# Two of three cross attentions of a decoder: groups of two sequences that alternate between the halves of the TensorE array

## The diff under test

Both `d_` and `h_` ("split") now take two sequences with both halves of their heads per group, in the order half 0, half 1, half 0, half 1. Scores are products over 64 rows in both; half 0 writes to one PSUM bank and half 1 to another, 256 columns of each. Four banks hold the scores of two groups, and the two ring banks of the stages before and after the groups are laid over two of them. The sums of `d_` are copied out every group (256 columns) and not every second (512). `b_` ("wide") keeps its products and their order.

```diff
-        r0, r1, s0, s1, t0, t1, v0, v1 = g.banks([cfg.name + n for n in ("r0", "r1", "s0", "s1", "t0", "t1", "v0", "v1")], ctx)
-        p_s, p_t, p_v, p_y = [s0, s1], [t0, t1], [v0, v1], t0
-        ring = Ring(g, cfg.name + "ring", [r0, r1])
+        p_s = ctx.enter_context(nc.psum_tensor(cfg.name + "s", [128, 4, BANK], F32))
+        t0, t1, v0, v1 = g.banks([cfg.name + n for n in ("t0", "t1", "v0", "v1")], ctx)
+        p_t, p_v, p_y = [t0, t1], [v0, v1], t0
+        ring = Ring(g, cfg.name + "ring", [p_s[:, 0, :], p_s[:, 2, :]])
...
-        SUM_GROUPS = 2 if kind == "paired" else 1
+        split = kind != "wide"
 
         def tile(n, k):
 
-            return (4 * (n // 2) + k, n % 2) if kind == "paired" else (2 * n + k // 2, k % 2)
+            return (2 * n + k % 2, k // 2) if split else (2 * n + k // 2, k % 2)
+
+        IN_TURN = (0, 2, 1, 3) if split else (0, 1, 2, 3)
+
+        def scores_of(n, k):
+
+            if split:
+                return p_s[:, 2 * (n % 2) + k // 2, k % 2 * 128:(k % 2 + 1) * 128]
+            return p_s[:, 2 * (n % 2) + 1, k * 128:(k + 1) * 128]
...
                 def score(n):
                     need(pe, ex_ready, n - 1)
-                    for k in range(4):
+                    for k in IN_TURN:
                         b, half = tile(n, k)
-                        to = p_s[n % 2][:, k * 128:(k + 1) * 128]
-                        if kind == "paired":
-                            r = slice(64 * half, 64 * half + 64)
-                            ins = pe.matmul(to, qk[r, b * 128:(b + 1) * 128], keysT[r, b * 128:(b + 1) * 128], start=True, stop=True)
-                        else:
-                            ins = pe.matmul(to, qk[:, (2 * b + half) * 128:(2 * b + half + 1) * 128], kT[:, b * 128:(b + 1) * 128], start=True, stop=True)
-                    ins.then_inc(s_done, 1)
+                        r = slice(64 * half, 64 * half + 64) if split else slice(0, 128)
+                        of_rows = b if kind == "paired" else 2 * b + half
+                        ins = pe.matmul(scores_of(n, k), qk[r, of_rows * 128:(of_rows + 1) * 128], kT[r, b * 128:(b + 1) * 128], start=True, stop=True)
+                        if k % 2:
+                            ins.then_inc(s_done, 1)
...
                 def weigh(n):
                     pe.wait_ge(probsT_ready, n + 1)
-                    need(pe, sum_ready, n // SUM_GROUPS - 1)
-                    bank = p_v[n // SUM_GROUPS % 2]
+                    need(pe, sum_ready, n - 1)
+                    bank = p_v[n % 2]
...
-                        for k in range(4):
+                        for k in IN_TURN:
                             b, half = tile(n, k)
-                            first = k * 128 if kind == "paired" else k // 2 * 128
+                            first = k % 2 * 128
                             ins = pe.matmul(bank[64 * half:64 * half + 64, first:first + 128], cols(keys, b, KW)[:, 0:DC],
                                             probsT[:, n % 2, k * 128:(k + 1) * 128], start=True, stop=True)
...
                 def sums_out(n):
-                    if n % SUM_GROUPS == SUM_GROUPS - 1:
-                        act.wait_ge(v_done, n + 1)
-                        i, width = n // SUM_GROUPS, 2 * SUM_GROUPS * sum_width
-                        act.activation(sumT[:, i * width:(i + 1) * width], p_v[i % 2][:, 0:width], ACT.Copy).then_inc(sum_ready, 1)
+                    act.wait_ge(v_done, n + 1)
+                    width = 2 * sum_width
+                    act.activation(sumT[:, n * width:(n + 1) * width], p_v[n % 2][:, 0:width], ACT.Copy).then_inc(sum_ready, 1)
...
                 def shifts(n):
-                    dve.wait_ge(s_done, n + 1)
-                    dve.tensor_reduce(max_neg[:, n % 2, :], p_s[n % 2][:, :].rearrange("p (h k) -> p h k", k=128), X_AXIS, ALU.max, negate=True).then_inc(max_ready, 1)
+                    dve.wait_ge(s_done, 2 * (n + 1))
+                    if split:
+                        scores = p_s[:, 2 * (n % 2):2 * (n % 2) + 2, 0:256].rearrange("p a (h k) -> p a h k", k=128)
+                        most = max_neg[:, n % 2, :].rearrange("p (a h) -> p a h", a=2)
+                    else:
+                        scores, most = p_s[:, 2 * (n % 2) + 1, :].rearrange("p (h k) -> p h k", k=128), max_neg[:, n % 2, :]
+                    dve.tensor_reduce(most, scores, X_AXIS, ALU.max, negate=True).then_inc(max_ready, 1)
```

More of the change, by code:

```diff
@@ L1401, in _ @@
                         weigh(n - LAG - 1)
-                pe.wait_ge(sum_ready, GROUPS // SUM_GROUPS)
+                pe.wait_ge(sum_ready, GROUPS)
                 for c in range(OC):
@@ L1440, in exps @@
                     for k in range(4):
-                        ins = act.activation(probs[:, n % RING, k * 128:(k + 1) * 128], p_s[n % 2][:, k * 128:(k + 1) * 128], ACT.Exp,
+                        ins = act.activation(probs[:, n % RING, k * 128:(k + 1) * 128], scores_of(n, k), ACT.Exp,
                                              bias=shift[:, n % 2, k:k + 1], scale=cfg.scale, accum_out=sums[:, n % 2, k:k + 1])
```

## The computation

```python
def _mha(x, y, ...):                      # H=16 heads, D=32; d_: y is the context (64 wide), causal=False
    xn = _ln(x, lnx_g, lnx_b)
    yn = _ln(y, lny_g, lny_b)
    q = jnp.einsum('bsc,hcd->bhsd', xn, wq)
    k = jnp.einsum('btc,hcd->bhtd', yn, wk)
    v = jnp.einsum('btc,hcd->bhtd', yn, wv)
    a = jax.nn.softmax(jnp.einsum('bhsd,bhtd->bhst', q, k) * D ** (-0.5), axis=-1)
    ...
    o = jnp.einsum('bhst,bhtd->bhsd', a, v)
    x_out = x + o @ li1_w + li1_b
    ...

def _L1_xattn_ref(q, k, v, Wq, bq, Wk, bk, Wv, bv, Wo, bo):      # h_: 16 heads of 8, context 64 wide
    qh = (q @ Wq + bq).reshape(B, LQ, HEADS, D_K).transpose(0, 2, 1, 3)
    kh = (k @ Wk + bk).reshape(B, LKV, HEADS, D_K).transpose(0, 2, 1, 3)
    vh = (v @ Wv + bv).reshape(B, LKV, HEADS, D_K).transpose(0, 2, 1, 3)
    scores = jnp.einsum('bhqd,bhkd->bhqk', qh, kh) * scale
    attn = jax.nn.softmax(scores, axis=-1)
    out = jnp.einsum('bhqk,bhkd->bhqd', attn, vh)
    return out.transpose(0, 2, 1, 3).reshape(B, LQ, D_MODEL) @ Wo + bo
```

## Baseline

| what (slowest core, core 2, unless noted) | value |
|---|---|
| profiled execution | 1649.79 us, span 1648.0 us |
| spans of the 8 cores | 1629.5 to 1648.0 us |
| TensorE / ScalarE / VectorE busy over the span | 89% / 67% / 66% |
| `d_`: first scores to last ones | 1307.2 to 1355.1 us |
| `d_`: granted TensorE clock 1314 to 1322, 1322 to 1330, 1330 to 1370 us | 0.50, 0.66, 0.81 |
| `h_`: first scores to last ones | 1560.5 to 1592.8 us |
| `h_`: granted clock 1558 to 1566, 1566 to 1606 us | 0.57, 1.00 |
| `h_`, steady: from one group to the next | 2.11 us (copies of sums start 1572.23, 1574.35, 1576.46) |
| busy TensorE 1330 to 1354 (`d_`), 1574 to 1590 (`h_`) | all of it |

### One profiled run, no edit

One profiled execution on the slowest core, in us unless ns is written; L12 is line 12 of the kernel. 1 busy time (PEld: TensorE's weight loads), 2 busy tenths in 40 slices (PEclk: granted clock), 3 DMA queues, 4 the chain that ended last, 5 costly groups with the idle time before them and its releaser, 6 DMA issues. The chain is left out here.

```text
span 1648.0 us, 60095 instructions; the slowest of 8 cores (1629.5 to 1648.0 us)
## 1 busy us (share of the span) xinstructions
PE 1461.6 (89%) x23220; PEld 1152.1 (70%) x23220; DVE 1081.9 (66%) x2632; ACT 1106.1 (67%) x5218; POOL 933.6 (57%) x1399
## 2 busy tenths in 40 slices
PE   5789999999999999999999999998497796997693
PEld 4567777777777777777777777776274484887472
DVE  4567777777777777777777777776453342435455
ACT  3678888888888888888888888887163352333362
POOL 1456777767777677776777767777332132332030
PEclk8999999999999999999999999999698677898796
DMA  7000000000000000000000000001203500000000
GB/s 174 8 6 8 9 6 12 9 9 9 7 11 10 8 9 7 10 9 8 10 7 10 9 8 9 8 7 31 62 1 111 163 1 1 1 1 1 1 1 7
DMA packets 31818, 32.07 MB, mean 19 GB/s; under 512 B 6512, under 2 KB 26928, under 8 KB 31024
## 3 DMA queue, kind: packets, MB, share of 16 engines
q1 hardware_dynamic: 31536, 28.23, 6.4%
HBM read 23.76 MB, written 0.26 MB: 15 GB/s over the span
## 5 line engine op out<-in xcount | busy, mean ns | idle before, releaser
L531 ACT ACTIVATE room<-a_s,a_shift 128x129 f32<-128x129 f32 (+1 forms) x2048 | 666.1, 360 | 25.5 <-DVE a_shift L635 25.4
L488 POOL TENSOR_TENSOR room<-room,a_rden 128x516 f32<-128x516 f32 (+1 forms) x512 | 416.8, 835 | 319.4 <-DVE a_rden L641 319.4
L531 ACT ACTIVATION_READ_ACCUMULATOR room<-a_s,a_shift 128x1 f32 x2048 | 462.4, 226 | 0.0
L634 DVE TENSOR_REDUCE a_shift<-a_s 128x4 f32<-128x516 f32 x256 | 178.1, 696 | 194.7 <-PE a_s L831 179.5
L546 ACT ACTIVATE room<-a_pt 128x512 f32<-128x512 f32 (+1 forms) x257 | 153.1, 596 | 188.9 <-PE a_pt L864 187.5
L831 PE MATMUL a_s<-a_keys_queries 64*64 64x128 f32 (+1 forms) x8192 | 226.5, 249 | 0.0
L498 POOL TENSOR_TENSOR a_oT_l<-room,a_oT_h 128x256 fp32r<-128x256 f32 x256 | 187.3, 732 | 20.5
L831 PEld LDWEIGHTS a_s<-a_keys_queries 64*64 64x64 f32 x8192 | 197.9, 135 | 0.0
L762 PE MATMUL a_work<-a_xT_h,a_wq_h 128*128 128x256 f32 x508 | 170.5, 336 | 9.7 <-DVE a_keys_queries L608 8.3
L608 DVE TENSOR_TENSOR a_keys_queries<-a_work,a_bq 128x512 f32<-128x512 f32 x254 | 172.8, 680 | 8.2 <-PE a_work L762 1.8
L876 PE MATMUL a_po<-room,a_v 128*64 128x256 f32 x1024 | 167.5, 405 | 5.2 <-DVE a_v L621 3.2
(11 more groups left out here) (449 smaller groups left out, 3149.5 us busy)
## 6 DMA issues: line engine op xcount, KB each, us to landing
a_early_v<-a_v SPq DMA_DIRECT2D x64, 64.0 KB, 2.0
a_x<-x SPq DMA_DIRECT2D x16, 128.0 KB, 2.4
w_f_w<-L_ffn_w1T SPq DMA_DIRECT2D x1, 2048.0 KB, 10.1
w_f_w<-L_ffn_w3T SPq DMA_DIRECT2D x1, 2048.0 KB, 16.4
w_g_keys<-L_attn_keys SPq DMA_DIRECT2D x1, 2048.0 KB, 9.8
nx_all<-L_attn_WqT SPq DMA_DIRECT2D x1, 1536.0 KB, 12.1
room<-L_xattn_a_li_w SPq DMA_DIRECT2D x5, 256.0 KB, 6.0
nx_all<-L_attn_WqT SPq DMA_DIRECT2D x2, 256.0 KB, 7.4
```

The source lines that it names most:

```text
L488: ins = pool.tensor_tensor(tiles, tiles, rden[:, u % 2, seg:seg + 4].rearrange("p (h a) -> p h a", a=1).broadcast_to([128, 4, width]), ALU ...
L531: ins = act.activation(probs[:, u % P_RING, to:to + width], s[:, first:first + width], ACT.Exp, bias=shift[:, par, seg:seg + 1], accum_out ...
L634: dve.tensor_reduce(by_slot(0), score_tiles(u, LATE_SINK, L_W), X_AXIS, ALU.max, negate=True).then_inc(shift_ready, 1)
```

## On the chip

The kernel now needs 1.3% less time.

The kernel went from 1649.3 us (median of 6 runs, those made beside the changed kernel among them) to 1630.3 us (median of 6, 1629.64 to 1631.34): a ratio of 0.9872 with a 95% interval of 0.9841 to 0.9903, 19.0 us less. The profiled execution took 1630.81 us, its slowest core a span of 1629.0 us (the cores 1623.9 to 1629.0).

The account below looks back on a forecast made before the run. TensorE was taken to bound both stages, with ScalarE next and setting the third; 16 us saved in the second and 4 to 5 in the third, about 20 off 1648.6, gave 1629 us, between 1620 and 1638.

Parts of the forecast that it names:

- TensorE is the limit of both stages: Second and third cross attention: TensorE never idle in the steady part, a group taking 3.16 us at clock 0.81 and 2.11 at full.
- The weighing costs what the third stage already paid: Second cross attention: weighing falls to the third's 0.58 us a group at full clock, from 0.97.
- The scores fall to half: Scores of both stages: two array halves about halve the step, to 0.5 us a group; TensorE then needs about 1.65.
- ScalarE is next and sets the third stage at 1.82 us: Third cross attention: ScalarE's own work is 1.78 us a group, so a group goes from 2.11 to about 1.82.
- The third stage saves 4 to 5 us: Third cross attention: 16 groups, each from 2.11 to about 1.82 us, save 4 to 5 us.
- The second stage saves 16 us: Second cross attention: a group takes 2.05 us instead of 3.16 at clock 0.81; taken as 1.0 us x 16.
- Nothing else moves: Rest of the kernel: the first cross attention doesn't move, and the sum holds only the second and third stages' savings.
- the rival: Second stage and after: denser array gets a lower clock, eating the weighing's gain; kernel near 1652 us; no separate chance given.
- Neighbours must be in different halves: Scores and weighing of both stages: the gain comes from neighbouring products sitting in different halves of the array.

## Review

### Why the prediction was right, and where a step of it missed

The main cause: the array's two 64-row halves (scores) and two 64-column halves (weighing) work at the same time once a group holds products for both, as each group of the changed kernel does. In the second cross attention at a granted clock of 0.81 the scores of a group went from 1.28 to 0.75 us and the weighing from 1.20 to 0.68, a group from 3.16 to 2.11, and the stage on the slowest core from 56.3 to 37.4 us; the kernel went from 1649.3 to 1630.3 us. That it is the overlap was shown by taking it away: with half 1's products made to wait for half 0's, and all else of the change kept, a group took 3.28 us instead of 1.82 at full clock, and 5.68 at half clock, where the kernel before took 4.94. Part of that is the waits themselves, but in that run the weight loads of one half's four instructions took 0.52 us, as long as those of both halves' eight in the changed kernel.

**TensorE is the limit of both stages, the second and the third cross attention: right.** It had no idle time before, and of all engines' work only its own got shorter; it is still without idle time in the steady part.

**The weighing costs what the third stage already paid, 0.58 us at full clock: right.** 0.59 was measured in the third at full clock, and 0.68 in the second at 0.81.

**The scores fall to half, 0.5 us at full clock: right mechanism, mis-sized term.** They take 0.65. The prediction halved the whole step, and a part of about 0.2 us of it doesn't halve. In the third stage the eight instructions had taken 0.89 us with transposes of the same 128-row shape behind them, and the transposes' loads began before the scores' had ended (1573.83 against 1572.94 + 0.97). In the second, with a 64-row shape and transposes of another shape behind them, they had taken 1.09 us at full clock: 0.20 more. Half of 0.89 is 0.45, and with that 0.20 it is the 0.65 that both stages now take. In the changed third stage the loads of the eight instructions take 0.52 us instead of 0.97, and those of the transposes begin 0.12 us after they end. The Trainium skill, "TensorEngine Tiling (Array Packing)", section Key Properties, says that changing the tiling mode drains the array; the 0.12 us gap agrees with it, and so do the 0.17 us that the loads idle at each other change of shape. With 0.58 us for the transposes instead of 0.55, TensorE needs 1.82 us a group at full clock and not 1.65. At 0.81 the miss was smaller, 2.11 us measured and 2.05 forecast, by luck: the prediction took every time to go with the clock, 1 / 0.81 = 1.23, while groups took 1.16 to 1.17 times as long at 0.81 as at full clock (2.11 and 1.82 after, 3.16 and 2.69 before).

**ScalarE is next and sets the third stage at 1.82 us: the number was right, the reason not.** A group takes 1.82 us, but because TensorE needs that. ScalarE's work happens to be as long, so this number was luck. With the row sums of the exponentials taken out, ScalarE was idle for about 0.4 us a group, the group stayed at 1.82 us and the kernel took 1618.3 us against 1617.3.

**The third stage saves 4 to 5 us: mis-sized.** It saved 2.7 on the slowest core. 16 x 0.29 is 4.6, but that counts every group as a steady one and leaves out the clock at the stage's start. In the old form 4.3 us of the stage ran at half the clock, in the changed one 11.2 us (1544.4 to 1555.6), and only then the full clock came. Put back alone to its old form, the third stage took 38.5 us instead of 35.6, 2.9 us, again with 4.1 us at half the clock instead of 10.9. Where the changed form spent 7.4 us there it took 34.3 us, 4.1 less than the old form. All sixteen cores with the old form had the short stretch and all cores with the new one a longer one, so it comes with the change; why is not shown.

**The second stage saves 16 us: right in size, and the slowest core got more by its clock.** Two cores at 0.81 with the same 10.2 us at half the clock took 54.7 us (core 3 before) and 39.3 us (core 0 after), 15.4 less. The slowest core saved 18.9, because its time at half the clock fell from 13.7 to 3.4 us as well, which wasn't forecast. Core 0 saved only 10.9: it had had the full clock there before and was at 0.81 in the run after.

**Nothing else moves: wrong, by 3.7 us.** The unchanged stages between the two attentions took 200.7 us instead of 197.0 on the slowest core. On every core that was granted 0.81 in the profiled executions, before and after, the 0.81 ended at 1428 to 1430 us. The second stage ended 19.8 us earlier, so more of the unchanged work fell ahead of that moment: 62.1 us of it ran at 0.81 instead of 45.6, and 46.8 at half the clock instead of 43.4, about 4 us by the estimate from the group times. On another chip a core of the changed kernel that had no 0.81 took 190.8 us for the same stages, beside 192.0 on a core of the kernel before that had none. The prediction named a rival, a denser array that is granted a lower clock through the second stage and what follows. The second stage spent less time at half the clock with the change (3.4 to 10.2 us instead of 10.2 or 13.7), the third more (above). In the stages between, the rival isn't what was seen: the 0.81 began at 1268 us, ahead of the first changed product, and lasted no longer than before. What starts and ends it isn't shown. So the forecast of 1629 against 1630.3 us measured owes part of its closeness to luck, errors that cancel: 2.9 us too little in the second stage, about 1.8 too much in the third, 3.7 given back and 1.1 won at the two ends that weren't in the sum.

**Neighbours must be in different halves: too strict.** The prediction took from the change that products of the two halves have to alternate. With half 0 twice and then half 1 twice the group took 1.84 us at full clock, the scores 0.66, and the kernel 0.9894 of the time of before (0.985 to 0.9939), overlapping with the changed kernel's 0.9865 (0.9844 to 0.9886). The Trainium skill, "TensorE: Matmul & The Clock Gate", Part 3, The mechanism, says that the engine looks ahead in its queue and pulls a load forward when it targets other rows of the array; that the loads of a half's scores aren't held up behind two products of the other half agrees with it. The trace shows more than loads that move ahead: with half 0 twice and then half 1 twice the scores' products themselves start in pairs 13 ns apart.

### What to carry to other kernels

If products need only 64 rows or 64 output columns of the array, put both halves' work between two waits of the same engine; the order among them didn't matter for four products, having both there did. Count such a step at half its time plus what a change of shape costs, here 0.89 / 2 + 0.20 = 0.65 us (the 0.20 from the same step in a 64-row shape, 1.09 - 0.89), and look whether the new shape differs from that of the step behind it: between scores and transposes of one shape there was no such cost. When work moves forward in time, look what clock it moves into: 3.7 of 19 us were lost in stages that nobody had touched. And when a kernel's time is that of its slowest core, read the granted clock of every core first: here one stage saved 18.9 us on one core and 10.9 on another, and only the first counted; cores at the same clock gave 15.4.

### What the runs showed that was not expected

- Two granted clocks that hold for long stretches: in the profiled execution before the change four cores had 0.81 wherever they weren't at 0.50 from 1268 to 1430 us and four had 1.00 there, and the two kinds of core ended 10.7 to 18.5 us apart (1642.5 to 1648.0 against 1629.5 to 1631.8). On the third chip all eight cores of the changed kernel had 1.00 from 1290 to 1300 us, and there the kernel before took 1639 us instead of 1649, the changed one 1617 instead of 1630.
- With half 1 waiting for half 0, TensorE was busy 98% of the time in the second stage by the records, and yet core 3 had a granted clock of 0.50 from 1317 to 1377 us, while core 1 of the same run had 0.91 to 1.00 from 1320 to 1360 us. The stage took 84.4 us on core 3 and 59.4 on core 1. 25 us went to the clock, and the waits themselves, at about 0.6 us in each of 16 groups, cost some 9 us. Whether the waits brought the low clock, and what tips a core to one side, isn't shown.
- ScalarE and TensorE need the same 1.82 us a group in the changed kernel at full clock. That ScalarE has no idle time in the trace did not mean that it was the limit.
